# Gated cross-attention with a routed feed-forward layer: queries, keys and values from split fp32r operands

## What was changed

Weights, context and normalised x are split into a high part (rounded to fp32r) and a low part (the rest), and queries, keys and values are each made in three fp32r products: high by high, low by high, high by low. ScalarE's copy out of PSUM gives the high part, as before it gave the whole; a new subtraction on VectorE gives the low part, in slot 0 for the context and in slot 3 for x. The weights are split once at the start, staged in the space of pT. The table of values has 17 columns a head where it had 32, and psO is set to zero once. The rows of b2 are loaded with W1, in turn 15, where they were loaded with W2 in turns 0 to 7. The order of the work in a turn stays.

```diff
@@ -87,7 +87,6 @@
         b1c = sb("b1c", [P, E, HK])
         bqk = sb("bqk", [P, 2, KC])
         bg_row = sb("bg_row", [P, E])
-        b2_row = sb("b2_row", [P, E, D])
         gate_in = sb("gate_in", [P, 2])
         gate_tanh = sb("gate_tanh", [P, 2])
         ident = sb("ident", [P, P])
@@ -143,19 +142,27 @@
 
             xg = first("xg", [P, G, D])
             cg = first("cg", [P, G, D])
-            xT = first("xT", [P, KC, G * P])
-            cT = first("cT", [P, KC, G * P])
+            xT_hi = first("xT_hi", [P, KC, G * P], F32R)
+            xT_lo = first("xT_lo", [P, KC, G * P], F32R)
+            cT_hi = first("cT_hi", [P, KC, G * P], F32R)
+            cT_lo = first("cT_lo", [P, KC, G * P], F32R)
             q_d = first("q_d", [P, KC, G * P])
             k_d = first("k_d", [P, KC, G * P])
-            wq = first("wq", [P, KC, D])
-            wkv = first("wkv", [P, KC, 2 * D])
+            wq_hi = first("wq_hi", [P, KC, D], F32R)
+            wq_lo = first("wq_lo", [P, KC, D], F32R)
+            wkv_hi = first("wkv_hi", [P, KC, 2 * D], F32R)
+            wkv_lo = first("wkv_lo", [P, KC, 2 * D], F32R)
             bv_col = first("bv_col", [P, KC])
             bv_b = first("bv_b", [P, KC, P])
             w2s = first("w2s", [P, HK, D])
             q_a = first("q_a", [P, 2, QUADS, G * P])
             k_a = first("k_a", [P, 2, QUADS, G * P])
-            v_a = first("v_a", [P, 2, G, NH, ROWS])
+            v_a = first("v_a", [P, 2, G, NH, DH + 1])
             pT = first("pT", [P, 3, 2, QUADS, P])
+
+            staged = pT[:].rearrange("p a i j k -> p (a i j k)")
+            wq = staged[:, 0:KC * D].rearrange("p (k n) -> p k n", k=KC)
+            wkv = staged[:, KC * D:3 * KC * D].rearrange("p (k n) -> p k n", k=KC)
             o_t = first("o_t", [P, QUADS, STRIPS, ROWS])
             aT = first("aT", [P, 2, KC, P])
             nm = first("nm", [P, 2, P])
@@ -169,6 +176,7 @@
 
 
         w1 = sb("w1", [P, E, KC, H])
+        b2_row = sb("b2_row", [P, E, D])
         with ExitStack() as between_phases:
             over = scoped(between_phases, "over", [1, E, MAXT])
             past = scoped(between_phases, "past", [1, LISTED, E])
@@ -211,6 +219,7 @@
         dummy_stored = sem("dummy_stored")
         mv_rdy, rstd_rdy, xn_rdy, xb_rdy = sem("mv_rdy"), sem("rstd_rdy"), sem("xn_rdy"), sem("xb_rdy")
         w_full = sem("w_full")
+        wqkv_hi, wqkv_lo, psO_zero, cT_hi_rdy, xT_hi_rdy = sem("wqkv_hi"), sem("wqkv_lo"), sem("psO_zero"), sem("cT_hi_rdy"), sem("xT_hi_rdy")
         cT_ev, xT_ev, q_ev, k_ev, v_rdy = sem("cT_ev"), sem("xT_ev"), sem("q_ev"), sem("k_ev"), sem("v_rdy")
         s_rdy, nm_rdy, t_rdy, p_rdy = sem("s_rdy"), sem("nm_rdy"), sem("t_rdy"), sem("p_rdy")
         o_rdy, o_read, aT_rdy = sem("o_rdy"), sem("o_read"), sem("aT_rdy")
@@ -375,12 +384,12 @@
                 sp.dma_start(w2s[:], W2[e].rearrange("(c p) n -> p c n", p=P)).then_inc(w2_ld, 16)
                 with nc.allow_non_contiguous_dma(reason="bias columns, once"):
                     sp.dma_start(b1c[:, e], b1[e].rearrange("(c p) -> p c", p=P)).then_inc(bias_ld, 16)
-                sp.dma_start(b2_row[:, e], b2[e].rearrange("(a n) -> a n", a=1).to_broadcast([P, D])).then_inc(bias_ld, 16)
 
             def load_w1(es):
 
                 for e in es:
                     sp.dma_start(w1[:, e], W1[e].rearrange("(c p) n -> p c n", p=P)).then_inc(w1_ld, 16)
+                    sp.dma_start(b2_row[:, e], b2[e].rearrange("(a n) -> a n", a=1).to_broadcast([P, D])).then_inc(bias_ld, 16)
 
             for t in TURNS:
                 if 0 <= t - 2 < NG:
@@ -587,6 +596,8 @@
                 act.dma_start(dst, src).then_inc(w_ld, 16)
             act.wait_ge(w_ld, 16 * N_W)
             act.activation(gate_tanh[:], gate_in[:], ACT.Tanh).then_inc(tanh_rdy, 1)
+            act.activation(wkv_hi[:], wkv, ACT.Copy).then_inc(wqkv_hi, 1)
+            act.activation(wq_hi[:], wq, ACT.Copy).then_inc(wqkv_hi, 1)
             act.activation(bq4[:], bqk[:, 0, :], ACT.Copy, scale=0.25).then_inc(act_step, 1)
             act.wait_ge(act_step, 1)
             give_credit(act, h_act)
@@ -602,11 +613,11 @@
 
             def ctx_out(g, c):
                 act.wait_ge(w_full, W_NO["cT", g, c] + 1)
-                act.activation(cT[:, c], w_bank("cT", g, c), ACT.Copy).then_inc(cT_ev, 1)
+                act.activation(cT_hi[:, c], w_bank("cT", g, c), ACT.Copy).then_inc(cT_hi_rdy, 1)
 
             def x_out(g, c):
                 act.wait_ge(w_full, W_NO["xT", g, c] + 1)
-                act.activation(xT[:, c], w_bank("xT", g, c), ACT.Copy).then_inc(xT_ev, 1)
+                act.activation(xT_hi[:, c], w_bank("xT", g, c), ACT.Copy).then_inc(xT_hi_rdy, 1)
 
             def x2_out(g, c):
                 act.wait_ge(w_full, W_NO["x2T", g, c] + 1)
@@ -787,6 +798,14 @@
                     ins = dve.bn_aggr(mv[:, b], stat[:, b])
                 ins.then_inc(mv_rdy, 1)
 
+            def ctx_low(g, c):
+                dve.wait_ge(cT_hi_rdy, KC * g + c + 1)
+                dve.tensor_tensor(cT_lo[:, c], w_bank("cT", g, c), cT_hi[:, c], ALU.subtract).then_inc(cT_ev, 1)
+
+            def x_low(g, c):
+                dve.wait_ge(xT_hi_rdy, KC * g + c + 1)
+                dve.tensor_tensor(xT_lo[:, c], w_bank("xT", g, c), xT_hi[:, c], ALU.subtract).then_inc(xT_ev, 1)
+
             def normal_x1(g):
                 dve.wait_ge(rstd2_rdy, g + 1)
                 if g >= 2:
@@ -851,6 +870,11 @@
             dve.wait_ge(tanh_rdy, 1)
             dve.wait_ge(const, 8)
             dve.wait_ge(setup, 11)
+            dve.memset(psO, 0.0).then_inc(psO_zero, 1)
+            dve.wait_ge(wqkv_hi, 1)
+            dve.tensor_tensor(wkv_lo[:], wkv, wkv_hi[:], ALU.subtract).then_inc(wqkv_lo, 1)
+            dve.wait_ge(wqkv_hi, 2)
+            dve.tensor_tensor(wq_lo[:], wq, wq_hi[:], ALU.subtract).then_inc(wqkv_lo, 1)
             dve.tensor_copy(base[:], erow[:])
             dve.tensor_copy(bv_b[:], bv_col[:].unsqueeze(2).to_broadcast([P, KC, P])).then_inc(bv_rdy, 1)
             for t in TURNS:
@@ -870,6 +894,9 @@
                         statistics2(G * tail + G - 1)
                     if tok_batch(t, w) is not None:
                         normalize(tok_batch(t, w))
+                    if w == 0 and has_ahead:
+                        ctx_low(ahead, 0)
+                        ctx_low(ahead, 1)
                     if w == 0 and has_tail:
                         moments2(tail)
                     if w == 0 and has_ahead:
@@ -881,6 +908,9 @@
                         logits_out(tail)
                     if proj_batch(t, w) is not None:
                         residual(proj_batch(t, w))
+                    if w == 3 and has_ahead:
+                        x_low(ahead, 0)
+                        x_low(ahead, 1)
                     if w == 4 and has_tail:
                         two_best(tail)
                     if w == 5 and has_tail:
@@ -1037,12 +1067,14 @@
 
                 g, b = n // G, n % G
                 pe.wait_ge(p_rdy, 2 * n + 2)
+                if n == 0:
+                    pe.wait_ge(psO_zero, 1)
                 if n > 0:
                     pe.wait_ge(o_read, n)
                 pe.wait_ge(v_rdy, KC * g + b // 2 + 1)
                 for j in range(QUADS):
                     for i in range(STRIPS):
-                        ins = pe.matmul(psO[ROWS * i:ROWS * (i + 1), j * P:(j + 1) * P], v_a[:, g % 2, b, QUADS * i + j],
+                        ins = pe.matmul(psO[ROWS * i:ROWS * i + DH + 1, j * P:(j + 1) * P], v_a[:, g % 2, b, QUADS * i + j],
                                         pT[:, (2 * n + i // 2) % 3, i % 2, j], start=True, stop=True)
                 ins.then_inc(o_rdy, 1)
 
@@ -1095,14 +1127,16 @@
                 bank_free("k", g, c)
                 pe.wait_ge(cT_ev, KC * (g + 1))
                 for k in range(KC):
-                    ins = pe.matmul(w_bank("k", g, c), wkv[:, k, c * P:(c + 1) * P], cT[:, k], start=(k == 0), stop=(k == KC - 1))
+                    for n, (w, cs) in enumerate(((wkv_hi, cT_hi), (wkv_lo, cT_hi), (wkv_hi, cT_lo))):
+                        ins = pe.matmul(w_bank("k", g, c), w[:, k, c * P:(c + 1) * P], cs[:, k], start=(k == 0 and n == 0), stop=(k == KC - 1 and n == 2))
                 ins.then_inc(w_full, 1)
 
             def queries(g, c):
                 bank_free("q", g, c)
                 pe.wait_ge(xT_ev, KC * (g + 1))
                 for k in range(KC):
-                    ins = pe.matmul(w_bank("q", g, c), wq[:, k, c * P:(c + 1) * P], xT[:, k], start=(k == 0), stop=(k == KC - 1))
+                    for n, (w, xs) in enumerate(((wq_hi, xT_hi), (wq_lo, xT_hi), (wq_hi, xT_lo))):
+                        ins = pe.matmul(w_bank("q", g, c), w[:, k, c * P:(c + 1) * P], xs[:, k], start=(k == 0 and n == 0), stop=(k == KC - 1 and n == 2))
                 ins.then_inc(w_full, 1)
 
             def values(g, j):
@@ -1111,8 +1145,9 @@
```

(7 more changed lines are left out.)

## What the kernel has to compute

```python
def _L0_xattn_ref(x, ctx, attention_mask, Wq, bq, Wkv, bkv, Wp, bp):   # 16 heads of 16
    q = _split_heads(x @ Wq + bq)
    kv = ctx @ Wkv + bkv
    k, v = _split_heads(kv[..., :D]), _split_heads(kv[..., D:])
    w = softmax(q k^T / sqrt(dh) + attention_mask)
    return (w v, heads joined) @ Wp + bp

def _L0_ffn_ref(x, Wg, bg, W1, b1, W2, b2):          # 8 experts, the 2 best of each token
    gates = the 2 largest of softmax((x Wg + bg) / 5), divided by their sum
    return sum over the two experts e of gates_e * (gelu(x W1[e] + b1[e]) W2[e] + b2[e])

x = x + tanh(g_xattn[0]) * _L0_xattn_ref(_layernorm(x), ctx_1024, mask, ...)
x = x + tanh(g_ffn[0]) * _L0_ffn_ref(_layernorm(x), ...)
```

## The kernel as it stood

| | before |
|---|---|
| time, median of 3 runs | 1136.06 us (1131.95 to 1140.48) |
| time of the profiled execution | 1136.58 us |
| its span | 1134.4 us |
| TensorE matmul busy | 1015.7 us (90%) |
| VectorE busy | 802.4 us (71%) |
| ScalarE busy | 577.7 us (51%) |
| GpSimd busy | 571.2 us (50%) |
| mean granted TensorE clock | 0.948 of full speed |

### Its profile

The page is one execution under the profiler, slowest core; times in us unless marked ns, Lnnn a source line. Parts: engine busy times, 40 slices in busy tenths (PEclk is TensorE's granted clock), DMA queues, the critical chain, the costliest instruction groups (busy, mean ns, idle before and its releaser), DMA issues.

```text
span 1134.4 us, 32461 instructions
## 1 busy us (share of the span) xinstructions
PE 1015.7 (90%) x11440; PEld 864.3 (76%) x11441; DVE 802.4 (71%) x2048; ACT 577.7 (51%) x1117; POOL 571.2 (50%) x447
## 2 busy tenths in 40 slices
PE   3989999999999999999988229999999999999994
PEld 2656766676676776767766229999999999999993
DVE  0255777876778676787765537888888888888882
ACT  1245455545555445454433125666666666666661
POOL 7323165646556366443543413656555565655654
PEclk9898999999999999999977559999999999999997
DMA  5445344554454444354352152555555555555553
GB/s 124 106 102 134 63 135 142 160 140 135 123 146 145 117 126 131 103 143 118 91 194 100 68 168 45 83 95 88 83 94 86 86 83 89 91 81 95 86 77 38
DMA packets 115570, 122.42 MB, mean 108 GB/s; under 512 B 22416, under 2 KB 100880, under 8 KB 115472
## 3 DMA queue, kind: packets, MB, share of 16 engines
q1 hardware_dynamic: 82960, 82.71, 27.3%
q0 software_dynamic: 26592, 36.46, 19.2%
q10 hardware_dynamic: 5920, 1.90, 0.7%
HBM read 56.12 MB, written 47.60 MB: 91 GB/s over the span
## 4 chain that ended last, share of the span: by engine, by line
PE 52%; SPq 14%; DMA 10%; DVE 9%; issue 6%; ACT 6%; ACTq 1%; POOL 1%; POOLq 1%; DVEq 0%
PE psX L1208 13%; PE psP L1222 13%; SPq L365 10%; DMA out<-y,xt 7%; PE psX L1024 6%; PE psP L1064 4%; PE psP L1045 4%; PE psW L1098 3%; SPq L357 3%; PE psW L1123 3%; DVE nm L740 2%; PE psW L1193 2%; ACT pT L596 2%; DMA q_a<-q_d 1%; PE psW L1105 1%
## 5 line engine op out<-in xcount | busy, mean ns | idle before, releaser
L560 POOL DMA_INDIRECT out<-y,xt x142 | 253.9, 1788 | 217.2 <-DMA out<-y,xt 148.4
L700 ACT ACTIVATE hT<-psX,b1s 128x256 f32<-128x256 f32 x284 | 138.3, 487 | 165.7 <-PE psX L1208 164.9
L740 DVE TENSOR_REDUCE nm<-psX 128x8 f32<-128x1024 f32 x128 | 155.7, 1217 | 71.4 <-PE psX L1024 71.4
L596 ACT ACTIVATE pT<-psX 128x1024 f32<-128x1024 f32 x128 | 130.8, 1022 | 130.1 <-PE psX L1031 129.5
L1024 PEld LDWEIGHTS psX<-k_a,q_a 17*128 17x128 f32 x2048 | 129.7, 193 | 75.3 <-issue 39.1
L1024 PE MATMUL psX<-k_a,q_a 17*128 17x128 f32 x2048 | 154.3, 290 | 32.9 <-DMA q_a<-m_sb 17.4
L1208 PE MATMUL psX<-xe_hi,w1s_hi 128*128 128x256 f32 x568 | 163.3, 288 | 3.3 <-DVE xe_lo L937 3.3
L1222 PE MATMUL psP<-w_hi,h_hi 128*128 x568 | 166.1, 292 | 0.0
L1208 PE MATMUL psX<-xe_hi,w1s_lo 128*128 128x256 f32 x568 | 162.2, 286 | 0.0
L1208 PE MATMUL psX<-xe_lo,w1s_hi 128*128 128x256 f32 x568 | 161.9, 285 | 0.0
L1222 PE MATMUL psP<-w_hi,h_lo 128*128 x568 | 160.5, 283 | 0.0
(11 more groups left out here) (153 smaller groups left out, 2092.2 us busy)
## 6 DMA issues: line engine op xcount, KB each, us to landing
xt<-routed_rows SPq DMA_DIRECT2D x71, 272.0 KB, 3.2
cg<-in_ctx SPq DMA_DIRECT2D x16, 512.0 KB, 5.2
xg<-in_x SPq DMA_DIRECT2D x16, 512.0 KB
k_a<-k_d SPq DMA_DIRECT2D x128, 64.0 KB
q_a<-q_d SPq DMA_DIRECT2D x128, 64.0 KB, 2.4
xr<-in_x SPq DMA_DIRECT2D x16, 512.0 KB, 4.2
out<-xr SPq DMA_DIRECT2D x16, 512.0 KB, 3.7
q_a<-m_sb SPq DMA_DIRECT2D x256, 2.0 KB
```

The source lines that it names most:

```text
L560: pool.indirect_dma_start(out, bass.IndirectOffsetOnAxis(ap=xt[:, k, a_, ID:ID + 1].bitcast(U32), axis=0), y[:, k % 2, a_, :], None, compu ...
L596: act.activation(pT[:, s % 3].rearrange("p i j k -> p (i j k)"), psT.rearrange("p i n -> p (i n)"), ACT.Exp).then_inc(p_rdy, 1)
L700: act.activation(hT[:, m], h, ACT.Gelu, bias=b1s[:, k % 2, m:m + 1])
L740: dve.tensor_reduce(nm[:, n % 2, 0:NH].rearrange("p (j i) -> p i j", i=STRIPS)[:, 2 * hf:2 * (hf + 1)], psS.rearrange("p i (j k) -> p i j ...
```

## Forecast, written ahead of the run

The last wait to end in each of the turn's eight slots sets the pace, not TensorE alone. +0.5 us times 13 turns (+6.5), about 3 at the start and 1 elsewhere: 1136 + 10 = 1146 us, range 1126 to 1158.

## Timing with the edit

The edit cost 1.8% of the run time.

| | before | after |
|---|---|---|
| time, median of 4 runs | 1138.27 us (1131.95 to 1140.63) | 1153.99 us (1148.09 to 1165.24) |
| ratio of the times | | 1.018, 95% interval 1.011 to 1.025 |
| span of the profiled execution | 1134.4 us | 1150.5 us |
| TensorE matmul busy | 1015.7 us | 996.9 us |
| VectorE busy | 802.4 us | 849.3 us |

A forecast was written before the change was run, and what follows sets the result against it.

The forecast's parts named there:

- the delay that the subtractions make in slot 0: Two context subtractions of 0.7 us each go in before slot 1's row maximum on VectorE, delaying it by 1.4 us.
- the turn's term: Each full turn: +1.4 us of delay less 0.9 of gains, so +0.5 us, times 13 turns = +6.5 us.
- 0.9 us of gains: Left per full turn: 0.4 us in slot 5, 0.3 in slot 7, perhaps 0.2 in narrower weight loads.
- Faster products: Six fp32r products of 512 columns on TensorE take about 1.4 us, against 1.99 for four fp32 records, partly overlapped.
- The two subtractions for x: They mostly fit into VectorE's idle 1.49 us ahead of slot 4's row maximum, but the queries then wait for them.
- In slot 4 no gain was forecast: The queries wait for the subtractions for x, which uses up the queries' gain in slot 4.
- the queries' gain: Faster queries products save 0.4 us each on TensorE; the saving of slot 5 stays in the turn.
- the keys' gain: Keys products get 0.4 us shorter, but in slot 2 TensorE waits for ScalarE's keys copy.
- the values' gain: Each half of the values gets 0.3 us shorter; lost in slot 6, where TensorE waits for VectorE's row maximum.
- a gain of 0.3 us: In slot 7 a gain of 0.3 us is left in each full turn.
- The narrower loads of the values' table: Narrower weight loads on TensorE save perhaps 0.2 us in each full turn.
- the weights' split: Splitting the weights at the start of the kernel adds about 3 us.

## Looking back

### Why the prediction was wrong in size

The forecast was 1146 us, 8 to 10 us above the kernel before, as a sum of +0.5 us in each of 13 full turns, 3 us at the start and 1 us elsewhere. Measured were 1153.99 against 1138.27 us. The direction was right, and so were the delay that the subtractions make in slot 0 and the slots in which faster products gain nothing. The time lies within the range of 1126 to 1158. What failed is the turn's term, of which 0.9 us of gains were to be left: 0.2 us were, so that a turn became 1.0 us longer and not 0.5. And the falls of the granted clock, which cost more on top, had no term.

**The main cause of the loss is VectorE's four subtractions a turn.** With extra idle products on TensorE, which keep its granted clock up in the attention phase, the changed kernel took 1155.63 us with the subtractions and 1129.45 without, and a turn 36.7 and 35.2 us; by the ratios to the kernel before timed beside each, 1.013 and 0.994, that is 1.9% or about 21 us, against a loss of 1.8%. With the subtractions kept but the products in fp32 as before, the kernel took 1164.49 us, and a turn 36.9 us against 35.5 before the change. Turns 1 to 14 together took 501.2 us before, 515.3 with the subtractions and fp32 products, 511.7 with fp32r and idle products, 516.7 in the changed kernel, and 496.4 with the idle products and no subtractions. The Trainium skill, VectorE: DVE Perf Modes, in its section on why PSUM operands drop a tier, says that an fp32 operation with an operand in PSUM gets no more than 1x, the basic rate; the two context subtractions of 512 elements each took 1.25 us together, which agrees but does not test it.

**The delay at the row maximum of slot 1: right.** The forecast had 1.4 us, from a subtraction of 0.7 us. The interval from the row maximum of slot 0 to that of slot 1 went from 5.30 to 6.49 us in every kernel with the subtractions and this order, and back to 5.30 without them. Two subtractions one behind the other took 1.25 us, and so it was 1.2 us.

**Faster products: priced about right, not collected.** Six fp32r products of 512 columns took 1.47 us against the 1.4 forecast. The step that failed is the next one, that 0.9 us of gains (0.4 in slot 5, 0.3 in slot 7, 0.2 in narrower weight loads) would be left in a full turn, with nothing lost to the subtractions for x. The medians of the intervals from the row maximum of each slot to the next, turns 3 to 13:

| slot | before | change | change, idle products | same without subtractions |
|---|---|---|---|---|
| 0 | 5.30 | 6.49 | 6.50 | 5.30 |
| 1 and 2 | 7.47 | 7.43 | 7.42 | 7.42 |
| 3 | 5.83 | 6.12 | 6.12 | 5.83 |
| 4 | 4.59 | 4.33 | 4.33 | 4.57 |
| 5 | 4.78 | 4.53 | 4.55 | 4.11 |
| 6 | 3.60 | 3.61 | 3.60 | 3.60 |
| 7 | 3.80 | 3.86 | 4.18 | 4.18 |

- The two subtractions for x were to fit mostly into the 1.49 us that VectorE idles ahead of slot 4's row maximum. They take 1.2 us, but start only when ScalarE's copy of the high part is there, 0.58 us into that gap. So the row maximum comes right behind them, and slot 3 is 0.29 us longer. After the change:

```profile
312.25 1.29 DVE L807 TENSOR_TENSOR xT_lo<-psW,xT_hi 128x512 fp32r<-128x512 f32 x2 [0.58 <-ACT xT_hi L620]
313.45 1.22 DVE L751 TENSOR_REDUCE nm<-psX 128x8 f32<-128x1024 f32 x1
...
317.71 0.16 DVE L833 FIND_INDEX8 topi<-top,prob 128x8 uint32<-128x8 f32 x1
317.79 1.21 DVE L751 TENSOR_REDUCE nm<-psX 128x8 f32<-128x1024 f32 x1
```

- In slot 4 no gain was forecast, as the queries would wait for the low part of x. They do (10 times between 150 and 560 us, 3.0 us in all), but this is not what decides: the row maximum of slot 5 starts right behind VectorE's own work of slot 4, the search for the two best experts, after the change as above, before it as below, and without the subtractions, where slot 4 took 4.57 us:

```profile
308.14 0.16 DVE L814 FIND_INDEX8 topi<-top,prob 128x8 uint32<-128x8 f32 x1
308.22 1.21 DVE L740 TENSOR_REDUCE nm<-psX 128x8 f32<-128x1024 f32 x1
```

- In slot 5 the queries' gain was put at 0.4 us. It is 0.67 us without the subtractions (4.78 to 4.11) and 0.25 with them. Slots 3, 4 and 5 together took 15.20 us before and 14.98 after; with the idle products they took 15.00 with the subtractions and 14.51 without. So the subtractions for x cost 0.5 us a turn, where the forecast had them cost the gain of slot 4 and no more.
- In slots 1 and 2 the keys' gain is lost with and without the subtractions (7.42 to 7.43 us, 7.47 before), and in slot 6 the values' gain is, both as forecast.
- In slot 7 a gain of 0.3 us was expected, and the median shows none. In turns 3 to 10 TensorE reaches the next turn's scores and waits there for the transfers that bring the queries to their strips: between 150 and 560 us it waited 8 times for 4.0 us in all, and before the change twice for 1.5 us. In turns 11 to 13, which have no such wait, slot 7 took 3.47 us: there the gain came.
- The narrower loads of the values' table were put at 0.2 us. The 32 records of the weighted values took 1.07 us against 1.08: nothing.

So the medians of the slots add up to 35.4 and 36.4 us, and turns without a fall of the clock took 35.4 and 36.4 us as well (medians): +1.0 us a turn, not +0.5. With the falls the median turn went from 35.5 to 36.7 us. Over turns 1 to 14 the two traces differ by 15.5 us (501.2 and 516.7), where the forecast had 6.5 for 13 turns.

**A term that the sum lacked: the granted clock.** In turns 1 to 14 37 us ran at 1.2 GHz, and 10 us before. Seven of the eight falls in these turns are in slot 0, behind a stretch of slots 7 and 0 in which TensorE waits: it was busy 2.05 us of the 3 in which the clock fell at 185.5 us. The subtractions and their waits alone do not do it: with fp32 products and all the subtractions, only 7 us ran at 1.2 GHz. The Trainium skill, TensorE: Matmul & The Clock Gate, says in its part on the clock gate that the throttled clock is the default and activity releases it; the idle products agree, since with them no fall began in slot 0 of these turns, and 3 us were left at 1.2 GHz. Idle time is not behind the other kind of fall, in slot 3, which stands in the traces before, after and with idle products: TensorE was busy 5.0 to 5.7 us of the 6 ahead of it, the last 2 with the router's 16 products of 8 columns. The idle products shortened turns 1 to 14 by 5.0 us (516.7 to 511.7), and cost 0.3 us a turn themselves (slot 7 in the table), so that 5 to 9 us is an estimate of what these falls cost. It is a second cause and not the main one. The whole time did not fall with the idle products, as in their trace turn 0, ahead of them, ran 27 us at 1.2 GHz and took 6.4 us longer. What the clock cost at the start and between the phases differed from trace to trace, and was not isolated.

**The ends.** The first row maximum starts 3.9 us later, with the weights' split forecast at 3; the late biases cost nothing that shows, as from the first row maximum of turn 15 to the first tile of the experts it took 101.1 us before (569.7 to 670.8) and 99.8 us after (588.6 to 688.4).

**What stays open.** Doing the statistics of the next x in slot 7 of the turn before took slot 0 to 4.76 us but slot 7 to 5.20, and the turn only from 36.7 to 36.4 us. So not one place on VectorE but its work ahead of several row maxima holds the turn. Whether any order hides the 2.5 us of the four subtractions was not tried. The clock is told from one trace of each kernel.

### What to carry to other kernels

When a product is made cheaper by work on another engine, price both in the slots of the turn: the saving counts only where TensorE's end releases the next step, the new work counts wherever that engine has no idle time ahead of something that TensorE waits for, counted from when its input is there. Follow the new work past the first gap that seems to hold it, since an engine that works in order carries the delay to its next handover. A cheaper product also means a less busy TensorE, so look at the granted clock after such a change.

### What the hardware showed that was not expected

Less work on TensorE came with a lower granted clock: with all the subtractions kept, 7 us of 510 ran at 1.2 GHz with fp32 products and 34 us with fp32r products, and 3 us with fp32r products and 15 idle ones a turn (1.8 us of TensorE's time). The clock also fell while TensorE was busy: in every trace it fell at least once in slot 3, behind 16 products of 8 columns, and in the trace with idle products and no subtractions in turns 3, 5 and 9. At 1.2 GHz the products of 512 columns started 0.43 us apart, and at 2.4 GHz 0.23 us apart.

Two subtractions that fill a gap by their length need not fit into it: 1.2 us of them did not fit into 1.49 us of idle time, as ScalarE's copy released them 0.58 us late.
